# Four-tile queries, keys and expert output, and a new order of turns, in a fused attention and expert kernel

### What does this kernel compute?

```python
# first layer: the state of its scan is not part of the output
xi  = layernorm(x) @ W_in + b_in
out = (inv(xi) @ W_sp + b_sp) * silu(xi @ W_g + b_g) @ W_out + b_out
x   = x + layernorm(layernorm(x) + out) * norm_w + norm_b
# second layer
u   = layernorm(x)
xn  = layernorm(u) * g1 + b1
q, k, v = xn @ Wq, xn @ Wk, xn @ Wv            # 16 heads of 8
h   = u + softmax(q k^T / sqrt(8)) v @ Wo
xf  = layernorm(h) * g2 + b2
cw  = weights of the best 2 of 8 experts from softmax(top2(xf @ Wg))
y   = sum over experts of cw * (relu(xf @ W1[e]) @ W2[e])
x   = x + h + y
```

### What does the change do?

`queries_keys` and the first half (`t == 0`) of `expert_out` are issued as four tiles of 32 columns of the array each instead of one of 128. In TensorE's slot `gate_rows` goes ahead of `turn_weighed`, `weigh(at(0), 1)` goes ahead of `turn_max(at(1), 0)`, and `turn_mix(at(-2))` goes from behind `weigh(at(0), 2)` to behind `turn_third(at(3))`. In ScalarE's slot the second half of `hidden` goes from the start of the next slot to ahead of `exponential(at(0), 5)`. The orders of VectorE and GpSimd stay.

```diff
 (ScalarE)
             def slot(at):
-                hidden(at(-3), 2)
                 nT_copy(at(2))
 ...
                 centred_third(at(3))
+                hidden(at(-2), 2)
                 exponential(at(0), 5)
                 weighed_copy(at(0), 0)
                 max_high(at(1), 0)
             def tail():
-                hidden(Batch(26), 2)
 ...
 (TensorE, queries_keys)
                 for w in range(2):
-                    ins = eng.matmul(bank_a[:, w * N:(w + 1) * N], w_qkvs[:, w, :], nT[:, :], start=True, stop=True)
+                    for c in range(0, P, 32):
+                        ins = eng.matmul(bank_a[c:c + 32, w * N:(w + 1) * N], w_qkvs[:, w, c:c + 32], nT[:, :],
+                                         start=True, stop=True)
 (TensorE, expert_out)
+                wide = P if t else 32
                 for j in range(HB):
-                    ins = eng.matmul(bank_d[:, t * D:(t + 1) * D], hidw[:, j, t * P:(t + 1) * P],
-                                     w_2[:, j, :], start=(j == 0), stop=(j == HB - 1))
+                    for c in range(0, P, wide):
+                        ins = eng.matmul(bank_d[c:c + wide, t * D:(t + 1) * D], hidw[:, j, t * P + c:t * P + c + wide],
+                                         w_2[:, j, :], start=(j == 0), stop=(j == HB - 1))
 (TensorE, slot)
                 scores_to_reduce(at(1), 1)
+                gate_rows(at(-2))
                 turn_weighed(at(-1))
-                gate_rows(at(-2))
                 scores_to_weigh(at(0), 2)
 ...
                 scores_to_weigh(at(0), 5)
+                weigh(at(0), 1)
                 turn_max(at(1), 0)
-                weigh(at(0), 1)
                 turn_third(at(3))
+                turn_mix(at(-2))
                 scores_to_weigh(at(0), 6)
                 scores_to_reduce(at(1), 6)
                 weigh(at(0), 2)
-                turn_mix(at(-2))
                 queries_keys(at(3))
                 expert_out(at(-3), 0)
                 scores_to_reduce(at(1), 7)
```

### What did one profiled run look like?

One profiled execution on the slowest core, in us unless ns is written; L12 is line 12 of the kernel. 1 busy time (PEld: TensorE's weight loads), 2 busy tenths in 40 slices (PEclk: granted clock), 3 DMA queues, 4 the chain that ended last, 5 costly groups with the idle time before them and its releaser, 6 DMA issues.

```text
span 676.9 us, 21268 instructions
## 1 busy us (share of the span) xinstructions
PE 654.1 (97%) x6978; PEld 440.7 (65%) x6978; DVE 561.6 (83%) x1658; ACT 555.5 (82%) x1153; POOL 532.7 (79%) x882
## 2 busy tenths in 40 slices
PE   7899899999999999999999999999999999999887
PEld 7886465666666666666666666666666666555466
DVE  5538789989998889988999888998899989878642
ACT  1155899999999999999999999999999999877731
POOL 6798787888888888888888898888888889741323
PEclk9899999999999999999999999999999999999999
DMA  4022233232333433423233343343333343322122
GB/s 106 16 55 58 60 77 88 71 92 67 95 88 97 96 78 92 96 72 95 70 88 89 96 97 85 85 97 87 80 73 83 88 97 88 78 77 66 42 74 53
DMA packets 98350, 54.02 MB, mean 80 GB/s; under 512 B 13761, under 2 KB 98241, under 8 KB 98241
## 3 DMA queue, kind: packets, MB, share of 16 engines
q1 hardware_dynamic: 98240, 52.67, 31.8%
HBM read 22.49 MB, written 4.46 MB: 40 GB/s over the span
## 4 chain that ended last, share of the span: by engine, by line
PE 86%; DVE 4%; SPq 3%; issue 2%; POOL 2%; ACT 2%; DMA 2%; POOLq 0%; ACTq 0%; DVEq 0%
PE bank_o L2014 18%; PE bank_s L1975 10%; PE bank_m L1958 10%; PE bank_d L2175 9%; PE bank_d L2153 8%; PE bank_a L2082 4%; PE bank_a L2103 4%; PE bank_a L2072 4%; PE bank_c L2030 3%; PE bank_c L2049 3%; SPq L364 2%; PE bank_d L2138 2%; PE bank_c L2117 2%; PE bank_c L1996 2%; PE bank_s L1905 2%
## 5 line engine op out<-in xcount | busy, mean ns | idle before, releaser
L1375 DVE TENSOR_REDUCE neg_max<-bank_m 128x4 f32<-128x1024 f32 x256 | 311.8, 1218 | 45.9 <-PE bank_m L1958 37.9
L925 ACT ACTIVATE probs<-bank_s 128x1024 f32<-128x1024 f32 x256 | 262.0, 1023 | 21.7 <-PE bank_s L1975 20.6
L2014 PE MATMUL bank_o<-probs,v_one 128*32 128x256 f32 x2048 | 136.8, 385 | 0.0
L749 POOL TENSOR_TENSOR hidw<-hid,mix_wide 128x512 f32<-128x512 f32 x64 | 80.3, 1273 | 31.0 <-DMA mix_wide<-mix_dram 31.0
L1958 PE MATMUL bank_m<-k_stack,q_stack 62*128 62x256 bf16 x1024 | 99.4, 272 | 4.4 <-DVE neg_max L1375 3.6
L1975 PE MATMUL bank_s<-q_stack,k_stack 64*128 64x256 bf16 x1024 | 99.6, 272 | 2.9 <-ACT probs L925 2.7
L2014 PEld LDWEIGHTS bank_o<-probs,v_one 128*32 128x32 f32 x2048 | 53.5, 109 | 45.9 <-issue 19.7
L2175 PE MATMUL bank_d<-w,hidw 128*128 128x128 f32 x512 | 70.3, 281 | 2.1 <-POOL hidw L749 1.5
L2175 PEld LDWEIGHTS bank_d<-w,hidw 128*128 128x128 f32 x512 | 63.8, 191 | 10.5 <-issue 7.2
L2153 PE MATMUL bank_d<-n4T,w_1s 128*32 128x256 f32 (+1 forms) x640 | 66.9, 381 | 0.8 <-ACT hid L1067 0.7
L1958 PEld LDWEIGHTS bank_m<-k_stack,q_stack 62*128 62x128 bf16 x1024 | 38.4, 94 | 37.7 <-issue 12.4
(11 more groups left out here) (130 smaller groups left out, 1355.9 us busy)
## 6 DMA issues: line engine op xcount, KB each, us to landing
mix_wide<-mix_dram SPq DMA_DIRECT2D x64, 256.0 KB, 4.0
q_stack<-parts SPq DMA_DIRECT2D x192, 64.0 KB, 2.3
k_stack<-parts SPq DMA_DIRECT2D x192, 64.0 KB, 2.1
xin<-in_L_attn_x_dram SPq DMA_DIRECT2D x32, 128.0 KB, 2.1
out_dram<-ob SPq DMA_DIRECT2D x32, 128.0 KB, 2.2
q_stack<-max_hi SPq DMA_DIRECT2D x64, 4.0 KB
q_stack<-max_lo SPq DMA_DIRECT2D x64, 4.0 KB
w<-in_L_ffn_W_dram SPq DMA_DIRECT2D x2, 256.0 KB, 3.2
```

Of the source, the lines that this page charges most:

```text
L749: eng.tensor_tensor(hidw[:, :, ts], hid[:, b.turnof(2), :, ts], mix_wide[:, :, ts], ALU.mult)\
L925: eng.activation(probs[:, 2 * j % P_RING:2 * j % P_RING + 2, :, :].rearrange("p e t n -> p (e t n)"), bank_s[:, :], ACT.Exp).then_inc(p_ok ...
L1375: eng.tensor_reduce(neg_max[:, b.turnof(2), j // 4, :, j % 4, :], bank_m[:, :].rearrange("p (g t n) -> p g t n", g=2, t=TT), AX_X, ALU.max ...
L2014: ins = eng.matmul(bank_o[32 * j:32 * (j + 1), u * N:(u + 1) * N], v_one[:, k, t, PAIRS * rows + PAIR_ORDER[at], :], probs[:, (2 * at + ro ...
```

### How fast was the old version?

| | before |
|---|---|
| median of 3 runs | 678.05 us (677.66 to 678.5) |
| the profiled execution | 678.66 us, span 676.9 us |
| TensorE matmul (PE) busy | 654.1 us, 97% |
| VectorE (DVE) busy | 561.6 us, 83% |
| ScalarE (ACT) busy | 555.5 us, 82% |
| GpSimd (POOL) busy | 532.7 us, 79% |
| granted TensorE clock, mean | 0.997 |
| `hidden` on ScalarE (L1067), mean of one | 465 ns, two to a half |
| `queries_keys` matmul (L2103), 128 records | 33.4 us |
| `expert_out` matmul (L2175), 512 records | 70.3 us |

### What did the forecast say?

TensorE, busy 97% of the span, was taken to bound the kernel. Terms of 1.2 + 0.3 - 0.25 = 1.25 us a turn, times 27, gave 34 us, taken as 32: 710 us, range 697 to 721.

### Faster or slower?

Slower: a run takes 6.5% more time than it did.

The changed kernel takes 722.61 us (median of 4 runs, 722.41 to 723.03) against 678.27 us (677.66 to 679.17): a ratio of 1.0653, 95% interval 1.0635 to 1.0672, that is 44.3 us slower. It was forecast slower, 710 us, range 697 to 721.

The account below looks back on a forecast made before the run.

Parts of the forecast that it names:

- The wait for mix_w: TensorE at the mixing weights' turn's new place: ready at 350.6, operand at 351.80, so it stands at least 1.2 us a turn.
- another phase: Rival in the main loop: mix_w comes in time after all, only 27 x 0.25 us saved, 671 us; faster given 0.10.
- The term of 0.3 us for ScalarE: Hidden half ahead of max_hi on ScalarE delays VectorE's max_lo, which precedes mix_w: 0.3 us added a turn.
- The step that failed: Over 27 main-loop turns, 34 us of loss was cut to 32, as some may return in small waits that vanish.
- The savings: In TensorE's turn of the main loop, seams and turns standing together save 0.2 to 0.3 us a turn.
- turns standing together: In TensorE's turn of the main loop, turns placed together save about 0.1 us.
- The seam from weighing to queries: On TensorE, the border from weighing values to the queries, both in four tiles, saves some 0.1 us a turn.
- The seam from queries to the expert half: On TensorE, the border from queries to experts, both in four tiles, saves some 0.1 us a turn.
- The gate rows' swap: In TensorE's turn, the swap counts as nothing, since both blocks wait for copies ending at about the same time.

### Why the prediction had the cause right and the time too low

**The main cause is the mixing weights' turn**, the transpose of the experts' weights `mix_w`. Moved up behind the third norm's turn, it makes TensorE, which works in order, stand still for mix_w, 1.29 us in each of the 27 slots (turns of the main loop). Moved alone in the kernel before, it took the time to 726.6 us (ratio 1.069); put back alone in the changed kernel, it took 722.6 us down to 692.4 us. Where it was moved alone, the second half of `hidden` on ScalarE, still in its old place, ended within 0.01 us of mix_w, and the turn waited for both.

**The wait for mix_w: forecast right, its size nearly.** The argument was that VectorE works without a gap from the fifth pair's maxima (started at 346.93 us, 0.43 us behind the scores that they reduce) to mix_w (ended at 351.80), 4.87 us, while TensorE needs only some 4.1 us from the start of those scores to the turn's new place: 1.2 us too early. After the change the same stretch of VectorE runs from 347.75 to 352.67, 4.92 us: it did not settle into another phase, because its start hangs on TensorE's own scores, again 0.43 us behind them. The whole piece of the slot, the turn included, grew by 1.51 us, where 1.2 + 0.3 was set down.

**The term of 0.3 us for ScalarE was three times too large, and a coincidence hid it.** It was to come from the second half of `hidden`, now ahead of `max_hi`, making VectorE's `max_lo` late, which stands ahead of mix_w. It measures 0.10 us: max_hi ends at 352.05 us, and max_lo starts 0.18 us behind the start of the step before it (351.90 to 352.08) instead of 0.08 (351.12 to 351.20). With the turn moved alone and the hidden half in its old place it is 0.08 us again. The wait of 1.29 us holds these 0.10; what filled the rest of the 1.5 us is the turn's own 0.21 us, which the forecast did not count at the new place. The early hidden half does cost about 6 us by itself (684.9 us with it moved alone, through a wait of 0.18 us for an exponential), but with the turn in its new place that wait is covered by the one for mix_w.

**The step that failed: the loss was taken to be one wait, some of which might come back.** So 34 us were cut to 32. It bred a second wait instead, 0.43 us a slot, 11.6 us in 27. The late scores leave VectorE idle for 1.23 us instead of 0.52 ahead of the last pair's maxima; its fourth norm (two steps, one for each half of the tokens) then starts later, at 358.30 us, and meets GpSimd's subtraction `rest` (358.49, 1.17 us long). In the kernel before the two norms ended at 356.88 us and the subtraction started at 356.89. Now the norms took 1.44 us instead of 0.59, the next maxima came late, and TensorE waited for them (0.66 us between two score blocks instead of 0.23).

The runs bear this out. With the mixing weights' turn moved alone the 0.66 us are there; with it put back alone they are 0.23. And with GpSimd's subtraction held back until the norms were written, the norms took 0.59 us again and the gap was 0.23 us again. The slot fell by 0.35 of the 0.43 us, as the wait for mix_w grew by 0.06 to 0.07 us. The time fell to 716.0 us, by 6.6 us: in the profiled executions 9.8 us came back up to the last mixing weights' turn, and 3.0 us were lost behind it. Why they were lost there stays open.

The Trainium skill bears on this pair: the page "SBUF — State Buffer", section "Who interferes with whom", says that VectorE and GpSimd share a pair of ports which a tensor_scalar in a two-port mode can take, and that whoever comes second is blocked until the first has finished. The trace agrees as far as it goes: a single norm took 334 ns at the least, and the second of the pair, which started at 358.55 us, 0.06 us behind the subtraction, took 1,190 ns and ended 0.08 us behind the subtraction's end (359.74 and 359.66 us); the ports themselves no row shows.

**The savings: right in sum, wrong in part.** Forecast were 0.2 to 0.3 us a slot, from two seams (borders where a block of four tiles follows another) and from turns standing together. The seam from weighing to queries is there (0.88 us instead of 1.00), and the turns together give 0.10 us. The seam from queries to the expert half gave nothing: 0.87 + 0.99 us with tiles, 0.86 + 0.99 without. Both blocks had 128 columns before and both have tiles now, so at that border no change of form went away; this is a reading of the rows, and no run tests it alone. Where a transpose stands ahead of the tiles it takes 0.1 us more. That makes most of the 4 us by which the tiles alone made the kernel before slower, 683.4 us (ratio 1.0056). The Trainium skill's page "TensorEngine Tiling (Array Packing)", section "Tiling Modes", says that a change of tiling mode drains the engine; the 0.20 us of the transpose ahead of tiles against 0.11 us ahead of a block of 128 columns fits that, though no row shows the drain itself.

**The gate rows' swap counted as nothing: right.** With the scores on either side, the gate rows and the turn of the weighed values take 2.03 us instead of 2.05. The reason given, two copies that end at about the same time, was not tested by a run.

In sum the forecast was 1.25 us a slot and 710 us; measured were 1.59 us and 722.6 us. The second wait of 0.43 us is what was missing; a part of it was made up by the 0.11 us that the turn no longer takes in its old place.

### What carries over to other kernels?

Before an operation is moved up in an in-order queue, take from the trace when its operand is finished and what that chain's start hangs on: if it hangs on the mover's own earlier work, the chain cannot settle ahead, and the wait returns in every turn of the loop. A new wait also shifts the other engines against each other, so look in the shifted timeline for pairs that did not overlap before, VectorE's and GpSimd's work in SBUF above all. And price a cut into tiles by the blocks that stand on either side of it, not by the block alone.

### What did the runs show of the hardware?

Four times as many matmul instructions cost nothing in themselves here: the expert half as 32 records of 32 columns took 0.99 us from start to start, and as 8 records of 128 columns 0.99 us. The seam had been priced as the same at every border of a block of tiles; it is not: tiles behind tiles saved 0.12 us in one place and nothing in the other, and tiles behind a transpose (128 rows by 16 columns) cost 0.1 us. And one VectorE norm of 128 x 128 float32 took 334 ns at the least, and 1,190 ns with GpSimd's subtraction of 128 x 512 running beside it.
